# Reordering the loads, the first rotation and the gate rows of a fused attention and expert kernel

### What does this kernel compute?

```python
def reference(x, ...):                       # x: (8, 512, 128)
    xn = _layernorm(x)
    s = main_attention(xn)                   # one head, complex projections, bias
    g = silu(ffn(xn))
    return x + s * g

def ffn(src):
    x = layernorm(src, ln1_g, ln1_b)
    q, k, v = heads(x @ wq), heads(x @ wk), heads(x @ wv)     # 16 heads of 8
    p = heads(pe @ wp)                                        # sin/cos of the distance i - j
    ac = einsum('bihd,bjhd->bhij', q, k)
    bd = einsum('bihd,phd->bhip', q, p)[:, :, i, i - j + S - 1]
    att = softmax((ac + bd) * scale)
    src = src + einsum('bhij,bjhd->bihd', att, v) @ wo
    x2 = layernorm(src, ln2_g, ln2_b)
    sel = sigmoid(x2 @ sel_w)                                 # 32 experts
    gate = top-4 of sel per token, 0 elsewhere
    h = relu(einsum('bsd,edh->bseh', x2, keys))
    return src + einsum('bseh,ehd,bse->bsd', h, values, gate)
```

### Which lines change?

Loads: the pack `key_tables` (512 KB) is split into `key_a` and `key_b` (256 KB each); `key_a` stays ahead of `tables` on ScalarE's queue, `key_b` goes to the end of SyncE's, and `back` moves ahead of `main`. VectorE forms `turn_w` and `turn_q` of the first quad before any table copy; it copies two slots of `k_a` instead of four, and later; ScalarE copies the first two. The four `k_b` slots of the first quad are all copied by ScalarE at tick -1 (GpSimd copied two of them before). The second rotation weights (`w1`) move from tick -2 to tick -6, ahead of `main0`. GpSimd's second memset moves ahead of the ticks. The first chunk of expert keys is fetched at tick 4, not 11. Expert layer: gate rows 0 to 3 are computed after hidden layers 10 to 13 instead of behind all of them; the rows then run four ahead, ScalarE's upper parts three ahead; hidden layer 14 stands behind `expert_out(2)` instead of `expert_out(0)`; the gates' transpose moves from hidden 7 to hidden 6.

```diff
--- before.py
+++ after.py
@@ -50,9 +50,11 @@
 
 STORED = 10
 HELD = 24
-GATES_AT = 7
-FUSE_LAG = 2
-OUT_LAG = 3
+GATES_AT = 6
+ROWS_AHEAD = 4
+FUSE_LAG = 1
+HIDDEN_LAG = 2
+HIGH_AHEAD = 3
 PARTS = 8
 SENT = 2
 OWN_FROM = 2
@@ -109,16 +111,17 @@
     "front": [("wk", P), ("wq_first", 2 * P)],
     "turn": [("wp_first", 2 * P), ("span2", 2 * P)],
     "back": [("wq_last", 2 * P), ("wp_last", 2 * P)],
+    "key_a": [("k_a", S)],
+    "key_b": [("k_b", S)],
     "tables": [("cos", S), ("sin", S)],
-    "key_tables": [("k_a", S), ("k_b", S)],
     "main": [("Wq", 2 * P), ("Wk", 2 * P), ("Wv", 2 * P), ("WoT", 2 * P), ("biases", 6), ("bo", P), ("wv", P)],
     "late": [("wo", P), ("sel", E), ("pick", E)],
 }
 WIDTH = {name: sum(n for _, n in parts) for name, parts in PACKS.items()}
-SETUP = ("main", "front", "turn", "back", "key_tables")
-
-
-def build(nc, x, first_in, front_in, turn_in, back_in, tables_in, key_tables_in, main_in, late_in, keys, values, out):
+SETUP = ("main", "front", "turn", "back", "key_a", "key_b")
+
+
+def build(nc, x, first_in, front_in, turn_in, back_in, key_a_in, key_b_in, tables_in, main_in, late_in, keys, values, out):
     spill_k = nc.dram_tensor("spill_k", (2, P, S), F32, kind="Internal").ap()
     spill_gate = nc.dram_tensor("spill_gate", (E, S), F32, kind="Internal").ap()
 
@@ -249,9 +252,9 @@
         early_tokens, late_tokens = slice(T // 2 * P, S), slice(0, T // 2 * P)
         early_acc = ps_guard[:, 0, early_tokens]
 
-        names = ("no_score x_in first_in x_in2 front_in turn_in back_in tables_in key_tables_in main_in late_in half_set memset_done "
+        names = ("no_score x_in first_in x_in2 front_in turn_in back_in tables_in key_a_in key_b_in main_in late_in half_set memset_done "
                  "stats_done mv_done var_ready rstd_ready zn_ready xn_ready zT_ps xfT_ready k_ps k_hi_done k_lo_done "
-                 "first_keys k_hi_spilled k_lo_spilled ka_copied ka_copied_a kb_copied kb_copied_p "
+                 "first_keys k_hi_spilled k_lo_spilled ka_first ka_copied ka_copied_a kb_copied "
                  "q_ps q_signed_done turn_q_done w_ps w_signed_done turn_w_done own_cleared own_moved0 own_moved1 "
                  "setup_ps setup_done row_cleared "
                  "v_ps v_done "
@@ -306,8 +309,8 @@
 
         front_steps = range(-FIRST, LEAD)
 
-        BESIDE_FRONT = {"main0": -6, "w1": -2, "q2": 0, "main2": 1, "ka": 2, "xnT": 3, "v": 5, "q3": 6, "y": 6, "vm0": 9,
-                        "kb": 10, "vm1": 12}
+        BESIDE_FRONT = {"w1": -6, "main0": -6, "kb0": -1, "q2": 0, "main2": 1, "ka": 2, "xnT": 3, "v": 5, "q3": 6, "y": 6,
+                        "vm0": 9, "kb": 10, "vm1": 12}
 
         def at_front(n):
 
@@ -401,7 +404,7 @@
 
 
 
-        CHUNK_TICKS = [(q, n) for q, ticks in enumerate(((3, 7, 11), (3, 11), (3, 7, 11), (5, 7, 9, 11, 13, 15)))
+        CHUNK_TICKS = [(q, n) for q, ticks in enumerate(((4, 8, 11), (3, 11), (3, 7, 11), (5, 7, 9, 11, 13, 15)))
                        for n in ticks]
 
         def chunk_at(q, n):
@@ -459,7 +462,12 @@
 
             return (s["hid_lo_done"], e + 1) if e < HELD else (s["held_lo_done"], e - HELD + 1)
 
-        MOE_TICKS = range(E + OUT_LAG)
+        MOE_TICKS = range(E)
+
+        def hidden_at(t):
+
+            e = STORED + 4 + t - HIDDEN_LAG
+            return e if STORED + 4 <= e < E else None
 
         def fused_at(t):
 
@@ -471,8 +479,8 @@
         def _(eng):
             half = T // 2
             eng.dma_start(xin[:, 0:half, :].rearrange("p t d -> p (t d)"), x[:, 0:half * P]).then_inc(s["x_in"], 16)
-            for name, src in (("first", first_in), ("front", front_in), ("main", main_in), ("back", back_in),
-                              ("late", late_in)):
+            for name, src in (("first", first_in), ("front", front_in), ("back", back_in), ("main", main_in),
+                              ("key_b", key_b_in), ("late", late_in)):
                 eng.dma_start(packs[name], src).then_inc(s[f"{name}_in"], 16)
 
             def chunk(c):
@@ -503,7 +511,7 @@
                                   turn_w[rows, 2 * n:2 * n + 2, :].bitcast(F32)).then_inc(s[f"own_moved{n}"], 16)
 
             quads = [range(QH * q, QH * q + QH) for q in range(2)]
-            eng.wait_ge(s["ka_copied"], 1)
+            eng.wait_ge(s["ka_first"], 1)
             eng.wait_ge(s["k_hi_done"], 1)
             for h in range(2):
                 eng.dma_start(k_a[RF:D, h, :].bitcast(F32), k_hi[h * HD:(h + 1) * HD, :].bitcast(F32))\
@@ -515,13 +523,11 @@
 
             def quad_rows(q):
 
-                if q == 1:
-                    eng.wait_ge(s["ka_copied_a"], 1)
+                eng.wait_ge(s[("ka_copied", "ka_copied_a")[q]], 1)
                 eng.wait_ge(s["k_hi_spilled"], 16)
                 k_rows(2 * q, (range(2, QH), quads[1])[q], "a")
                 eng.wait_ge(s["k_lo_spilled"], 16)
                 eng.wait_ge(s["kb_copied"], q + 1)
-                eng.wait_ge(s["kb_copied_p"], 1)
                 k_rows(2 * q, quads[q], "b")
 
             quad_rows(0)
@@ -564,8 +570,10 @@
                     own_weights(1)
                 if m == 10:
                     quad_rows(1)
+                if m == 4:
+                    chunk(0)
                 if m == 11:
-                    for c in range(STAGE):
+                    for c in range(1, STAGE):
                         chunk(c)
             for q in range(NQ):
                 for n in range(TICKS):
@@ -966,6 +974,11 @@
                         i = tr(mis[0:E, t * P:(t + 1) * P], gate[:, t, :], ident)
                     i.then_inc(s["gateT_ps"], 1)
                 hidden(k)
+                if k == STORED:
+                    wait("pick_done", 1)
+                    wait("gateT_done", 1)
+                if k >= STORED:
+                    gate_row(k - STORED)
                 if k == 1:
 
                     logits()
@@ -973,17 +986,12 @@
                     hidden_low(0)
                     hidden_low(1)
                     main_attend(3)
-            wait("pick_done", 1)
-            wait("gateT_done", 1)
-            gate_row(0)
-            for t in MOE_TICKS:
-                if t + 1 < STORED:
-                    gate_row(t + 1)
-                if OUT_LAG <= t < OUT_LAG + HELD:
-                    expert_out(t - OUT_LAG)
-                e = fused_at(t - 1)
-                if e is not None and e + 4 < E:
-                    hidden(e + 4)
+            for t in range(HELD):
+                if t + ROWS_AHEAD < STORED:
+                    gate_row(t + ROWS_AHEAD)
+                expert_out(t)
+                if hidden_at(t) is not None:
+                    hidden(hidden_at(t))
 
             def held_out(o, e, tokens, first):
                 eng.wait_ge(*hi_done(e))
@@ -1063,13 +1071,8 @@
                 eng.scalar_tensor_tensor(turn_q[:, q, :], query_bank[q], q_low, q_signed[:, q, :].bitcast(F32),
                                          ALU.mult, ALU.subtract).then_inc(s["turn_q_done"], 1)
 
-            wait("key_tables_in", 16)
-            eng.tensor_copy(k_a[:, 0:QH, :], part("k_a").unsqueeze(1).to_broadcast([P, QH, S]))\
-                .then_inc(s["ka_copied"], 1)
             turn_weights(0)
             turn_queries(0)
-            wait("k_hi_done", 1)
-            eng.tensor_tensor(k_lo, ps_score[:, 1, :], k_hi.bitcast(F32), ALU.subtract).then_inc(s["k_lo_done"], 1)
 
             def turn(h):
                 for n, (rot, table) in enumerate(((rot_a, cos_u), (rot_b, sin_u))):
@@ -1097,8 +1100,13 @@
                 ready(n - LEAD)
                 if n == -FIRST:
                     turn_queries(1)
-                if n == 0:
+                    wait("k_hi_done", 1)
+                    eng.tensor_tensor(k_lo, ps_score[:, 1, :], k_hi.bitcast(F32), ALU.subtract)\
+                        .then_inc(s["k_lo_done"], 1)
                     turn_weights(1)
+                    wait("key_a_in", 16)
+                    eng.tensor_copy(k_a[:, 2:QH, :], part("k_a").unsqueeze(1).to_broadcast([P, QH - 2, S]))\
+                        .then_inc(s["ka_copied"], 1)
                 for piece in at_front(n):
                     if piece in ("q2", "q3"):
                         turn_queries(int(piece[1]))
@@ -1222,9 +1230,11 @@
                 hi, lo = parts_of(e)
                 eng.tensor_tensor(lo, hid_bank[e % 4], hi.bitcast(F32), ALU.subtract).then_inc(s["held_lo_done"], 1)
 
+            for e in range(ROWS_AHEAD):
+                stored(e)
             for t in MOE_TICKS:
-                if t < STORED:
-                    stored(t)
+                if t + ROWS_AHEAD < STORED:
+                    stored(t + ROWS_AHEAD)
                 e = fused_at(t)
                 if e is not None:
                     fused(e)
@@ -1279,7 +1289,7 @@
             wait = lambda name, n: eng.wait_ge(s[name], n)
             half = T // 2
```

(27 more changed lines are left out.)

### What does the profiler show before the change?

One profiled execution on the slowest core, in us unless ns is written; L12 is line 12 of the kernel. 1 busy time (PEld: TensorE's weight loads), 2 busy tenths in 40 slices (PEclk: granted clock), 3 DMA queues, 4 the chain that ended last, 5 costly groups with the idle time before them and its releaser, 6 DMA issues.

```text
span 173.4 us, 2461 instructions; the slowest of 8 cores (165.9 to 173.4 us)
## 1 busy us (share of the span) xinstructions
PE 161.4 (93%) x783; PEld 111.3 (64%) x783; DVE 119.8 (69%) x238; ACT 100.4 (58%) x192; POOL 103.4 (60%) x92
## 2 busy tenths in 40 slices
PE   6967999998999999999999999999976999999990
PEld 2525776766474765567455628888835888888980
DVE  4449479997787896969683862748248785699044
ACT  3170367978767785778585944547642454487021
POOL 4449857679948775799920320530047889999221
PEclk9997599999999999999999999999996999999998
DMA  6793412172202200302120334000099957000001
GB/s 123 225 290 124 125 31 59 36 217 90 63 25 90 84 26 1 112 24 91 61 87 1 93 94 123 0 0 6 15 175 313 404 202 232 4 4 0 0 0 62
DMA packets 7621, 16.10 MB, mean 93 GB/s; under 512 B 1140, under 2 KB 2616, under 8 KB 7608
## 3 DMA queue, kind: packets, MB, share of 16 engines
q1 hardware_dynamic: 7032, 14.50, 27.8%
q10 hardware_dynamic: 576, 1.44, 3.1%
HBM read 13.58 MB, written 0.85 MB: 83 GB/s over the span
## 4 chain that ended last, share of the span: by engine, by line
PE 74%; DMA 12%; ACT 5%; DVE 3%; POOL 1%; issue 1%; ACTq 1%; SPq 0%; DVEq 0%; POOLq 0%
PE ps_acc L754 9%; PE ps_score L740 8%; PE ps_score L741 7%; DMA prob<-in_key_tables 5%; PE ps_guard L696 4%; DMA k_b<-spill_gate 4%; PE ps_acc L958 3%; PE ps_acc L957 3%; PE ps_acc L960 3%; PE ps_turn L696 3%; PE ps_turn L681 2%; PE ps_guard L878 2%; PE ps_turn L934 2%; DMA stage<-in_keys 2%; PE ps_turn L940 2%; PE ps_turn L935 2%
## 5 line engine op out<-in xcount | busy, mean ns | idle before, releaser
L1085 DVE TENSOR_REDUCE rowmax<-ps_guard 128x1 f32<-128x512 f32 x34 | 22.8, 686 | 10.3 <-PE ps_guard L696 10.2
L1501 POOL TENSOR_TENSOR u_b<-rot_a,u_a 78x512 fp32r<-78x512 f32 x16 | 20.6, 1286 | 11.4 <-ACT u_a L1321 11.2
L1559 POOL TENSOR_TENSOR u_b<-prob,u_a 128x512 fp32r<-128x512 f32 x12 | 15.3, 1291 | 16.3 <-ACT u_a L1443 16.0
L740 PE MATMUL ps_score<-u_a,k_a 128*128 128x512 f32 x56 | 23.0, 411 | 0.9 <-ACT prob L1389 0.8
L1489 POOL TENSOR_TENSOR rot_a<-rot_a,rot_b 128x512 f32<-128x512 f32 x16 | 20.5, 1280 | 4.1 <-DVE rot_b L1081 3.9
L741 PE MATMUL ps_score<-u_b,k_b 107*128 107x512 f32 x56 | 22.2, 396 | 0.0
L1085 DVE TENSOR_REDUCE rowmax<-ps_turn 128x1 f32<-128x512 f32 x30 | 19.9, 686 | 0.1
L1389 ACT ACTIVATE prob<-ps_score 128x512 f32<-128x512 f32 x28 | 16.4, 596 | 4.8 <-PE ps_score L741 4.2
L1389 ACT ACTIVATE over_vals<-ps_score 128x512 f32<-128x512 f32 x24 | 14.1, 596 | 7.4 <-PE ps_score L741 7.4
L754 PE MATMUL ps_acc<-prob,vhead 128*32 128x512 f32 x64 | 16.5, 604 | 0.0
L740 PEld LDWEIGHTS ps_score<-u_a,k_a 128*128 128x128 f32 x56 | 10.5, 188 | 7.3 <-ACT prob L1389 2.1
(11 more groups left out here) (268 smaller groups left out, 412.7 us busy)
## 6 DMA issues: line engine op xcount, KB each, us to landing
k_b<-spill_gate SPq DMA_DIRECT2D x6, 512.0 KB, 6.5
k_a<-spill_gate SPq DMA_DIRECT2D x5, 512.0 KB, 9.9
stage<-in_keys SPq DMA_DIRECT2D x8, 256.0 KB, 3.2
stage<-in_values SPq DMA_DIRECT2D x8, 256.0 KB, 3.1
u_b<-u_a SPq DMA_DIRECT2D x8, 112.0 KB
prob<-in_main SPq DMA_DIRECT2D x1, 643.0 KB, 11.3
prob<-in_key_tables ACTq DMA_DIRECT2D x1, 512.0 KB, 9.5
tables_pack<-in_tables ACTq DMA_DIRECT2D x1, 512.0 KB, 11.5
```

Source lines behind the costliest of these rows:

```text
L740: mm(o, k_a[:, slot(h), keys_at], u_a[:, slot(h), :], start=True, stop=False)
L1085: eng.tensor_reduce(rowmax[:, n // TICKS, n % TICKS:n % TICKS + 1], work["guard", n][0], X, ALU.max)\
L1501: eng.tensor_tensor(u_b[0:D, slot(h), :], rot_a[0:D, h % 2, :], u_a[0:D, slot(h), :].bitcast(F32), ALU.subtract).then_inc(s["u_lo_done"], 1)
L1559: eng.tensor_tensor(lo, hidden_of(e), hi.bitcast(F32), ALU.subtract).then_inc(s["hid_lo_done"], 1)
```

### What were the times without the change?

| | |
|---|---|
| time, median of 3 runs (lowest to highest) | 174.28 us (172.79 to 174.4) |
| profiled execution: its time / span of its slowest core | 175.22 us / 173.4 us |
| spans of cores 0 to 7 | 173.4, 165.9, 169.5, 167.9, 166.7, 173.4, 167.3, 173.0 us |
| mean granted TensorE clock of cores 0 to 7 | 0.970, 0.999, 0.990, 1.000, 0.997, 0.967, 0.991, 0.977 |
| PE busy | 161.4 us (93%) |
| DVE / ACT / POOL busy | 119.8 (69%) / 100.4 (58%) / 103.4 us (60%) |
| chain that ended last | PE 74%, DMA 12%, ACT 5%, DVE 3% |

### What was predicted before the run?

TensorE was taken to bound the kernel except at the front and where expert gating begins. 174.3 - 2.5 - 2.7 = 169.1 us, with perhaps one more from the throttle; forecast 168.8 us, range 165.5 to 172.3.

### Faster or slower?

The kernel now needs 4.1% less time.

The changed kernel takes 166.12 us (median of 4 runs, 165.73 to 167.47), the kernel before beside it 173.53 us (172.41 to 174.4). The ratio is 0.959, 95% interval 0.950 to 0.967: 4.1% faster.

The account below looks back on a forecast made before the run.

Parts of the forecast that it names:

- the weights ahead of the copies free the front: Front, VectorE: rotation weights formed before the table copies, GpSimd freed of its copies; first guard 3 us earlier or more.
- the cosine product is then bound by the arrival of its tables: Front, VectorE: first cosine product waits only for its tables, at 12.5 to 13.5 us instead of 14.47; first guard near 16.
- 2.5 us for the front: Front: gain of 2.5 us, after the second head's later products take some back; the TensorE-bound attention passes it on.
- no more for the early fetch of the expert keys: Fetching the first chunk of expert keys earlier was counted as adding nothing to the front's 2.5 us.
- 2.5 to 3 us for the experts: Start of gated experts: gating near 124 us, two more expert outputs ahead of the gates' DMA, which starts 0.7 us earlier.
- one more: Clock: the throttle on the slowest cores could give one more microsecond beyond the front and expert terms.
- The way to end slower: TensorE waits at tick -6 for later main weights; holes lower one core's clock, giving 176 us; slower by over 1%: 0.06.

Follow-up runs that it names:

- the front part alone: The changed kernel with all expert-layer changes taken back; ratio to the kernel before 0.984 (0.974 to 0.993), executions at 168.7, 169.0, 170.5 and 187.6 us.

### Why was the prediction right, and which of its steps were not?

**The outcome.** 168.8 us was forecast, range 165.5 to 172.3, and 166.12 us measured. The direction and the two places (the front and the start of the gated experts) were right. The size was 2.7 us short, and the weight of the parts was wrong: 5.2 us were counted for a shorter path and at most one for the clock, while the path of a core with the full clock shrank by 2.3 us and the rest came from losses of single cores. That the two errors went opposite ways, so that the number fell into the range, is in part luck.

**The main cause.** The changed kernel is faster because TensorE's holes (stretches without work) in the first 40 us and at the gated experts are gone or short. Each cost its own length, and some were followed by a stretch at the lower level of the clock (0.50 in the windows, that is 1.2 of 2.4 GHz). On the two slowest cores before, the low clock took 5.1 us each, and TensorE stood idle 2.9 and 2.6 us longer than on the fastest core; together that is about the 7.5 us by which they were behind it. In the profile of the changed kernel no core lost the clock. The time is that of the slowest of eight cores, so it nearly always contained such a loss. On the fastest core the change took about 3 us (165.9 to 162.7), on the slowest about 8 (173.4 to 165.7). What closes the front holes is the order of the loads: the changed kernel with the old load order, and all its other parts, took 171.9 us instead of 166.1. In its profile TensorE had 0.92 of 2 us of work from 12 to 14 us on its slowest core, then half the clock until about 28 us, and its first score came at 36.7 us; a core of the same execution without the hole had it at 29.2 us and ended at 163.9 us. So the load order costs a core with the full clock next to nothing, and the slowest one up to 7.5 us. That a hole brings the low clock is seen in how they go together, not in each case: over eight profiles 10 of 32 cores with the old load order lost the clock early, none of 32 with the new one, yet one of the ten (core 2 of the kernel before) had stood idle only 0.23 us between 10 and 14 us.

The Trainium skill, in TensorE: Matmul & The Clock Gate, section "HAM oscillation — how this bites in real kernels", describes this: waits for DMA between bursts of matmuls drop the engine to half rate, and the penalty is half of the throttled time. The trace agrees on the price: almost 14 us at 0.50 are 6.8 us lost, of the 7.5 us by which that first score was late. The drop itself did not follow every such wait.

**Step "the weights ahead of the copies free the front": not what counts.** The prediction charged the delay at the front to VectorE, 3.82 us of wait for the key tables and 1.23 us of copies, and named the new order of its work as the remedy. With all four copies put back ahead of the weights, and the new loads kept, the kernel took 166.0 us, as without. The copies fit into idle time, from 8.20 to 9.43 us on core 0, because `key_a` (256 KB) lands near 8 us; on core 5 before, the pack of 512 KB had landed at 11.2 us. What held VectorE was that pack. With the pack split but the old load order VectorE's weights started as early (9.60 us on core 3), and it was the tables and `back` that came late.

**Step "the cosine product is then bound by the arrival of its tables": near in time, wrong in the wait.** It came at 12.44 us on core 2, where 12.5 to 13.5 was estimated, but behind a wait of 0.88 us for TensorE's rotation product; seven of eight cores waited for that product and one for the tables. The first guard came at 15.8 us on core 2 (15.5 to 16.6 over the cores), where 16 was forecast.

The Trainium skill, in DMA: Bandwidth & Descriptors, section "Issuing engines are not separate DMA queues", says that transfers issued by different engines run on the same 16 DMA engines and interleave. The trace is in line with it: with `key_b` ahead of the tables on ScalarE's queue and `main` ahead of `back` on SyncE's, the waits for the tables and for `back` ended within 0.2 us of each other on core 3, near 13.3 us, and each had held up an engine.

**Step "2.5 us for the front": met by the time, but not by the path.** With the front part alone the time fell by 1.6% (0.7 to 2.6%), about 3 us. But on a core without low clocks the first score came only 0.8 us earlier (29.1 to 28.4 us, core 1), and another core before had it at 28.7 us already; on core 5, one of the two slowest, it came 4.2 us earlier. So the term was too large for the path, and the gain in time is that of cores that had lost the clock.

**Step "no more for the early fetch of the expert keys": wrong.** With that fetch late again the kernel took 167.7 us, 1.6 us more, though timed on another occasion. ScalarE does the chunk between exponents in a fixed order, so its wait for the DMA (1.65 us) becomes a wait of TensorE (1.54 us). The row that says so was in the trace before: an idle time of 2.31 us of ScalarE ended by the chunk's DMA, on a core that then fell to half the clock.

**Step "2.5 to 3 us for the experts": near in the time, too large for the path.** The front part alone (169.0 us, the middle one of its three fastest executions) and the full change (166.1) differ by 2.8 us, timed apart. Gating began 7.1 us earlier on core 5, but 5.1 us of that is lead from the front; the reordered gate rows gave 2.0 us, and three expert outputs instead of one stand ahead of hidden layer 14, as forecast. On a core with the full clock the stretch from the attention's output product to the last block of experts shrank by only 1.0 us (51.2 to 50.2, core 1); on cores that had lost the clock there it shrank by 4 to 6 us. The prediction had both in it, but put the clock at "one more" microsecond. With 13 useless matmuls in the hole of the old kernel the full clock stood from 131 to 136 us on all eight cores, where three cores had 0.50 to 0.67. This speaks for the hole as the cause, but it is one profile, and the kernel did not get faster (median 177.1 us against 172.8). With the front part alone the clock was full there too, with a hole of up to 1.68 us. So what brings the low clock at the experts stays open; what the profiles show is that no core with the new expert part lost it at this place, in five profiles of eight cores.

**The way to end slower.** It was said that TensorE would wait at tick -6, the first step of its fixed order beside the rotations, for the late main weights, with a hole that draws the lower clock. In the changed kernel `main` landed at 12.8 us on core 2, before TensorE asked for it at 13.7, and there was no hole. With the load order undone TensorE waited at that same tick, for `back`, and the loss was of the size that was named, 7.5 us on a core.

### What carries over to other kernels?

When the time is that of the slowest of several cores, compare the cores first: the distance between the fastest and the slowest, at different granted clocks, shows what holes in TensorE's work and low clocks cost, and a change that only closes holes can win it. Before crediting a new order of instructions, look at the arrival of what they wait for; here splitting a pack and reordering the loads was what counted, and the order on VectorE was not. A wait of a helper engine that stands in a fixed order between pieces of TensorE's input is on the path, however small its own work.

### What did the runs show of the hardware that was not expected?

Holes of the same length were not always followed by the lower clock: with the old load order, cores 0, 3 and 5 had 0.98, 0.92 and 0.84 us of work from 12 to 14 us and fell to half, core 6 had 0.84 us and kept the full clock, and ended at 164.9 us. In the changed kernel core 2 worked 0.34 of 2 us from 28 to 30 us and kept it too. And core 2 of the kernel before fell to 0.50 near 16 us, though it had worked 1.77 and 1.88 of 2 us in the two windows before. The low stretch after such a hole had no fixed length either: about 7 us on core 5, more than 13 us on core 3. Which core is hit changed from execution to execution.
